# A masked attention layer in 24 pairs of row blocks: the final sum of a pair one step earlier, the row stages of the next pair one step later

## The chip, the core and the metric

The kernel runs on one core of a Trainium2 chip. The metric is the device time of one execution in microseconds; before the change it is 963.51 us, the median of three runs (959.12 to 964.23). TensorE is called PE here, VectorE DVE, ScalarE ACT, GpSimd POOL, and SyncE, whose queue issues all the DMAs, SP.

## The reference

x is 6144 x 128 and adj 6144 x 6144 (int32, sparse); input (6144 x 128) and weight (128 x 128) belong to the layer.

```python
h = maximum(layernorm(x), 0.0)
scores = where(adj > 0, einsum('md,de,ne->mn', h, weight, input), NEG_PAD)
out = x + softmax(scores / 0.07, axis=1) @ input
```

## The kernel before

The rows of x are cut into 48 blocks of 128, taken two at a time: 24 **pairs**. For each pair the kernel makes 2 x 6144 columns of scores, masks them, takes row maxima, exponentiates, and multiplies the probabilities by the input. All matmuls on real data are made of three float16 matmuls (high x high, high x low, low x high).

The work is written out by hand in **steps**. One step is 512 columns of scores of one row block, so a pair has STEPS = 24 of them, and every engine runs its own loop over the same global step G (L296, L375, L500, L585, L748), with g = G mod 24. What an engine does for a pair at an offset from that pair's first step is given by constants (L62 to L73) through `at(G, first, every, count)`. A **unit** is 1024 columns, two steps; a **tile** is 256 columns of both blocks of a pair. Each engine executes its instructions in the order written, and semaphores hold them back; nothing else sets the order. A pair j is in flight for nearly three periods of 24 steps, so in period p the scores of pair p, the product of pair p-1 and the end of pair p-2 lie beside each other.

The stages in the order of the data:

- `row_stats`, `row_moments` (DVE, g = 4 and 5) and `normalise` (POOL, g = 8) make the layer norm of the next pair's rows, h_norm.
- `transpose_h` (PE, L388, at the end of step g = Q_TURN) transposes h_norm with two matmuls (L395) into `ps_ht(j)` (L248), which is a half of one bank of `ps_out`. For j >= 3 it waits for `out_ready >= j - 2` (L393): the other half of that bank holds the transposed output of the pair three before, which `finish` reads.
- `scale_h` (ACT, L524, g = Q_SCALE) makes h_full and h_hi from it (L529, L532); `split_h` (POOL, L351, g = Q_SCALE + 1) makes h_lo. The first score matmul of the next pair, at g = 0, waits for h_lo.
- `scores` (PE, L411): three matmuls per step (L423 to L425) into one of two units of `ps_scores`. At an even step it waits until the unit before the last has been masked.
- `make_mask` (DVE, L677, even steps, L681) turns a unit of adj into 0 or a large negative number; `add_mask` (DVE, L684, odd steps, L698) adds it to the scores and takes the maximum; `row_max` after each block's last unit.
- `exponent` (ACT, L542, L548) works on a unit of one block.
- Half of the tiles are turned by PE (`turn_tile`, L439), and split by ACT into pt_hi (`split_hi`, L540) and by DVE into pt_lo (`split_lo`, L718); the other half is split by POOL (`split_planes`, L365 and L369) and turned by a DMA transpose (`turn_planes`, L282).
- `multiply_tile` (PE, L443, L463 to L465) adds one tile per step to `ps_out[:, j % 2, 0]`. The last one of pair j is at step 24j + 58.
- `copy_out_t` (ACT, L551, at COPY = 60), `turn_out` (PE, L475, L478, at the end of step TURN_OUT = 62) and `finish` (DVE, L727, at FINISH = 64, which is g = 16 two periods later) give the result: two instructions (L733) that read ps_out, scale it, and add x. `finish` increments out_ready. `store_out` (SP, L286) is at FINISH + 1.

In a step DVE goes through: make_mask (even g), row statistics, split_lo (g mod 4 = 0 or 1), add_mask (odd g), finish, invert_sum. PE goes through: scores, turn_tile (g mod 4 = 0 or 1), multiply_tile, turn_out, transpose_h. So before the change `turn_out` of a pair is on PE at the end of g = 14, `finish` on DVE in g = 16 behind that step's make_mask and split_lo, and `transpose_h` on PE at the end of g = 17.

Of the kernel before, what the change touches and what calls it, by code (L numbers as in the profile page):

```python
# [38 lines left out]
def gnn_attention(nc, x, adj, inp, weight, out):  # L39
# [28 lines left out]
    PV_DMA = STEPS + 11  # L68
    COPY = PV_DMA + PER_UNIT * UNITS + 1
    TURN_OUT = COPY + 2  # L70
    FINISH = TURN_OUT + 2
    Q_TURN = 17
    Q_SCALE = 18  # L73
    END = STEPS * PAIRS + FINISH + 1
    SPLIT_V = HALF + 2
    VT_SLOT = 4
# [3 lines left out]
    assert D == P and PAIRS >= 4 and N % UNIT == 0 and N // TILE == STEPS  # L80
    assert FINISH - 2 * STEPS <= Q_TURN < Q_SCALE < STEPS
    assert (PV_DMA - PV_PE) % PER_UNIT == 0 and RB % X_BLOCKS == 0 and UNITS % ADJ_UNITS == 0

    def at(G, first, every, count):

        for j in range(max(0, (G - first) // STEPS - 2), min(PAIRS, (G - first) // STEPS + 1)):
            k, odd = divmod(G - STEPS * j - first, every)
            if odd == 0 and 0 <= k < count:
                yield j, k
# [30 lines left out]
    with ExitStack() as ctx:  # L120
# [132 lines left out]
        def _(sp):  # L253
            def load_x(t):
                if t >= X_RING:
                    sp.wait_ge(out_ready, X_PAIRS * (t - X_RING + 1))
                sp.dma_start(x_in[:, t % X_RING], x.rearrange("(t p b) d -> t p b d", p=P, b=X_BLOCKS)[t]
                             ).then_inc(x_loaded, 16)
# [27 lines left out]
            def store_out(j):  # L286
                sp.wait_ge(out_ready, j + 1)
                sp.dma_start(pairs_of(out)[j // X_PAIRS, j % X_PAIRS], out_sb[:]).then_inc(out_stored, 16)
# [7 lines left out]
            for G in range(END):  # L296
# [9 lines left out]
                if g == 0 and odd == 0 and 1 <= t and X_PAIRS * t < PAIRS:  # L306
                    load_x(t)
                for jj, _ in at(G, FINISH + 1, 1, 1):
                    store_out(jj)
            for jj, _ in at(END, FINISH + 1, 1, 1):  # L310
                store_out(jj)
# [3 lines left out]
        def _(pool):  # L315
# [26 lines left out]
            def normalise(j):  # L342
                deviation(j)
                if j >= 1:
                    pool.wait_ge(ht_ready, j)
                for b in range(2):
                    last = nc.gpsimd.tensor_scalar(h_norm[:, b, :], x_pair(j)[:, b, :], moments[:, b, 0:1],
                                                   rstd[:, b:b + 1], ALU.subtract, ALU.mult)
                last.then_inc(norm_done, 1)

            def split_h(j):  # L351
                pool.wait_ge(h_scaled, 2 * j + 2)
                nc.gpsimd.tensor_tensor(h_lo[:, j % 2, :], h_full[:], h_hi[:, j % 2, :], ALU.subtract
                                        ).then_inc(h_lo_done, 1)
# [20 lines left out]
            for G in range(END):  # L375
# [5 lines left out]
                if g == 8 and j < PAIRS - 1:  # L381
                    normalise(j + 1)
                if g == Q_SCALE + 1 and j < PAIRS - 1:
                    split_h(j + 1)

        @block.tensor
        def _(pe):
            def transpose_h(j):  # L388
                pe.wait_ge(norm_done, j + 1)
                if j == 1:  # L390
                    pe.wait_ge(ut_lo_done, HALF)
                if j >= 3:
                    pe.wait_ge(out_ready, j - 2)  # L393
                for b in range(2):
                    last = nc.tensor.transpose(ps_ht(j)[:, b * P:(b + 1) * P], h_norm[:, b, :], ident[:])  # L395
                last.then_inc(ht_ready, 1)
# [78 lines left out]
            def turn_out(j):  # L475
                pe.wait_ge(out_t_copied, j + 1)
                for b in range(2):
                    last = nc.tensor.transpose(ps_out[:, j % 2, 1, b * P:(b + 1) * P], out_t[:, b * P:(b + 1) * P],  # L478
                                               ident[:])
                last.then_inc(out_turned, 1)  # L480
# [19 lines left out]
            for G in range(END):  # L500
# [16 lines left out]
                for jj, _ in at(G, TURN_OUT, 1, 1):  # L517
                    turn_out(jj)
                if g == Q_TURN and j + 1 < PAIRS:
                    transpose_h(j + 1)  # L520

        @block.scalar
        def _(act):
            def scale_h(j):  # L524

                act.wait_ge(ht_ready, j + 1)
                if j >= 1:
                    act.wait_ge(h_lo_done, j)
                nc.scalar.activation(h_full[:], ps_ht(j), ACT.Relu, scale=H_LIFT / TEMPERATURE).then_inc(h_scaled, 1)  # L529
                if j >= 2:  # L530
                    act.wait_ge(scores_ready, 2 * UNITS * (j - 1))
                nc.scalar.activation(h_hi[:, j % 2, :], ps_ht(j), ACT.Relu, scale=H_LIFT / TEMPERATURE  # L532
                                     ).then_inc(h_scaled, 1)
# [17 lines left out]
            def copy_out_t(j):  # L551
                act.wait_ge(pv_done, last_of[j] + 1)
                if j >= 1:
                    act.wait_ge(out_turned, j)
                nc.scalar.activation(out_t[:], ps_out[:, j % 2, 0, :], ACT.Copy, scale=v_unscale[:, 0:1]
                                     ).then_inc(out_t_copied, 1)
# [28 lines left out]
            for G in range(END):  # L585
# [14 lines left out]
                for jj, _ in at(G, COPY, 1, 1):  # L600
                    copy_out_t(jj)
                if g == Q_SCALE and j + 1 < PAIRS:
                    scale_h(j + 1)

        @block.vector
        def _(dve):
# [63 lines left out]
            def split_v(u):  # L670
                cols = slice(u * UNIT, (u + 1) * UNIT)
                dve.wait_ge(v_hi_done, u + 1)
                nc.vector.scalar_tensor_tensor(out=v_lo[:, cols], in0=v_stage[:, cols], scalar=scale[:, 0:1],
                                               in1=v_hi[:, cols], op0=ALU.mult, op1=ALU.subtract
                                               ).then_inc(v_lo_done, 1)
# [51 lines left out]
            def finish(j):  # L727
                dve.wait_ge(out_turned, j + 1)
                dve.wait_ge(inv_ready, 2 * j + 2)
                if j >= 1:  # L730
                    dve.wait_ge(out_stored, 16 * j)
                for b in range(2):
                    last = nc.vector.scalar_tensor_tensor(  # L733
                        out=out_sb[:, b, :], in0=ps_out[:, j % 2, 1, b * P:(b + 1) * P],
                        scalar=inv_sum[:, j % 2, b:b + 1], in1=x_pair(j)[:, b, :], op0=ALU.mult, op1=ALU.add)
                last.then_inc(out_ready, 1)
# [11 lines left out]
            for G in range(END):  # L748
# [18 lines left out]
                if odd == 0 and 0 <= u < UNITS:  # L767
                    split_v(u)
                for jj, _ in at(G, FINISH, 1, 1):
                    finish(jj)  # L770
# [21 lines left out]
```

## Time and profile before

| | |
|---|---|
| median of 3 runs | 963.51 us (959.12 to 964.23) |
| the profiled execution | 966.11 us, its span 964.2 us |
| PE busy | 919.1 us, 95% |
| DVE busy | 839.6 us, 87% |
| POOL busy | 743.1 us, 77% |
| ACT busy | 541.0 us, 56% |
| granted clock of PE | 0.994 of full speed on average |
| HBM read, written | 157.35 MB, 3.15 MB |

Busy times are of one profiled execution, shares are of its span. Instructions on one engine overlap a little in the records, since the next starts before the one before has drained, and the ends of matmuls are modelled; starts are the safer column. In a timeline row the columns are start, duration, engine, line, operation, tile written and tiles read, shapes and count; a bracket at the end is the idle time of the engine before it and what ended that.

### The profile page before, as it was taken

The numbers are of one execution on the slowest core, as the hardware profiler recorded it, in microseconds if no ns is written. First come the engines' busy times: TensorE is split into PE (matmuls) and PEld (weight loads), VectorE is DVE, ScalarE is ACT, GpSimd is POOL, SyncE is SP. The second block draws the span as 40 slices with busy tenths as digits, with TensorE's granted clock in tenths as the row PEclk, the third lists the DMA queues.
The fourth block names the chain that finished last, engine by engine and source line by source line (L and its number), as shares of the span: only waits on it lengthen the run. The fifth ranks groups of instructions, "written<-read, shape, count | busy, mean of one in ns | idle before, by whom it ended". The sixth has DMA issues, their size and how long they took to land. (4 is left out here: it accounts for less than half of the span.)

```text
span 964.2 us, 19245 instructions
## 1 busy us (share of the span) xinstructions
PE 919.1 (95%) x6507; PEld 662.0 (69%) x6507; DVE 839.6 (87%) x1523; ACT 541.0 (56%) x968; POOL 743.1 (77%) x1374
## 2 busy tenths in 40 slices
PE   5869999999999999999999999999999999999997
PEld 3326777777777777777777777777777777777776
DVE  4899989889988988998898999889988989998873
ACT  4455555555555555555655555655556655556564
POOL 1139879779788788797797887887977978878776
PEclk9989999999999999999999999999999999999999
DMA  9469999999999999999999999999999999999946
GB/s 321 175 215 222 271 248 253 273 245 267 268 253 237 266 264 266 263 238 275 233 261 264 274 235 265 265 247 255 265 281 232 260 269 246 238 269 256 193 93 121
DMA packets 328753, 237.25 MB, mean 246 GB/s; under 512 B 306256, under 2 KB 315600, under 8 KB 316368
## 3 DMA queue, kind: packets, MB, share of 16 engines
q1 hardware_dynamic: 328656, 236.04, 98.2%
q8 instruction: 51, 0.84, 0.4%
q14 instruction: 46, 0.38, 0.2%
HBM read 157.35 MB, written 3.15 MB: 166 GB/s over the span
## 5 line engine op out<-in xcount | busy, mean ns | idle before, releaser
L369 POOL TENSOR_TENSOR planes<-probs,planes 128x256 f16<-128x256 f32 x576 | 406.8, 727 | 0.0
L698 DVE CUSTOM_DVE_ANT_0 probs<-ps_scores,adj_in,s_unscale 128x1024 f32<-128x1024 f32 x288 | 368.2, 1279 | 18.5 <-issue 0.9
L365 POOL CAST planes<-probs 128x256 f16<-128x256 f32 x576 | 256.1, 474 | 155.4 <-issue 142.0
L540 ACT CAST pt_hi<-ps_pt 128x512 f16<-128x512 f32 x288 | 168.1, 584 | 365.4 <-PE ps_pt L439 364.0
L548 ACT ACTIVATE probs<-probs,exp_bias 128x1024 f32<-128x1024 f32 x288 | 331.9, 1152 | 22.4 <-DVE exp_bias L712 22.3
L718 DVE TENSOR_TENSOR pt_lo<-ps_pt,pt_hi 128x512 f16<-128x512 f32 x288 | 197.0, 684 | 76.2 <-ACT pt_hi L540 75.7
L681 DVE TENSOR_SCALAR adj_in<-adj_in 128x1024 f32<-128x1024 int32 x288 | 242.6, 842 | 0.0
L423 PE MATMUL ps_scores<-ut_hi,h_hi 128*128 128x512 f16 x576 | 219.5, 381 | 17.1 <-DVE unit_max L698 12.2
L425 PE MATMUL ps_scores<-ut_hi,h_lo 128*128 128x512 f16 x576 | 219.5, 381 | 0.0
L424 PE MATMUL ps_scores<-ut_lo,h_hi 128*128 128x512 f16 x576 | 219.3, 381 | 0.0
L439 PEld LDWEIGHTS ps_pt<-ident,probs 128*128 128x128 f32 x1152 | 143.4, 141 | 53.2
L439 PE MATMUL ps_pt<-ident,probs 128*128 128x128 f32 x1152 | 172.8, 273 | 0.0
L463 PE MATMUL ps_out<-planes_t,v_hi 128*128 128x256 f16 x576 | 157.0, 273 | 1.7 <-DMA planes_t<-planes 1.7
L463 PE MATMUL ps_out<-pt_hi,v_hi 128*128 128x256 f16 x576 | 157.0, 273 | 0.8 <-DVE pt_lo L718 0.8
L464 PE MATMUL ps_out<-planes_t,v_lo 128*128 128x256 f16 x576 | 157.0, 273 | 0.0
L465 PE MATMUL ps_out<-planes_t,v_hi 128*128 128x256 f16 x576 | 157.0, 273 | 0.0
L465 PE MATMUL ps_out<-pt_lo,v_hi 128*128 128x256 f16 x576 | 157.0, 273 | 0.0
L464 PE MATMUL ps_out<-pt_hi,v_lo 128*128 128x256 f16 x576 | 157.0, 273 | 0.0
L425 PEld LDWEIGHTS ps_scores<-ut_hi,h_lo 128*128 128x128 f16 x576 | 56.6, 98 | 68.7 <-issue 1.3
L423 PEld LDWEIGHTS ps_scores<-ut_hi,h_hi 128*128 128x128 f16 x576 | 56.5, 98 | 37.2 <-DVE unit_max L698 16.1
L463 PEld LDWEIGHTS ps_out<-planes_t,v_hi 128*128 128x128 f16 x576 | 56.4, 98 | 21.5 <-DMA planes_t<-planes 2.2
L463 PEld LDWEIGHTS ps_out<-pt_hi,v_hi 128*128 128x128 f16 x576 | 56.3, 98 | 21.1 <-DVE pt_lo L718 1.0
(67 smaller groups left out, 670.2 us busy)
## 6 DMA issues: line engine op xcount, KB each, us to landing
adj_in<-adj SPq DMA_DIRECT2D x96, 1536.0 KB, 7.3
planes_t<-planes SPq DMA_TRANSPOSE x288, 6.5
x_in<-x SPq DMA_DIRECT2D x6, 512.0 KB, 4.0
probs<-v SPq DMA_DIRECT2D x6, 512.0 KB, 7.3
y<-out_sb SPq DMA_DIRECT2D x24, 128.0 KB, 3.0
w_sb<-w SPq DMA_DIRECT2D x1, 64.0 KB, 3.8
```

Of the source, the lines that this page charges most:

```text
L365: nc.gpsimd.tensor_copy(planes[:, s, 0, :, b, :], p).then_inc(plane_hi_done, 1)
L369: last = nc.gpsimd.tensor_tensor(planes[:, s, 1, :, b, :], p, planes[:, s, 0, :, b, :], ALU.subtract)
L423: nc.tensor.matmul(dst, h_hi[:, j % 2, rows_of], ut_hi[:, cols], start=True, stop=False)
L424: nc.tensor.matmul(dst, h_hi[:, j % 2, rows_of], ut_lo[:, cols], start=False, stop=False)
L425: last = nc.tensor.matmul(dst, h_lo[:, j % 2, rows_of], ut_hi[:, cols], start=False, stop=True)
L439: last = nc.tensor.transpose(ps_pt[:, t % 2, c, b, :], probs[:, slot[j, b, u], col:col + P], ident[:])
L463: nc.tensor.matmul(acc, v_hi[:, v], hi, start=(p == first_of[j] and c == 0), stop=False)
L464: nc.tensor.matmul(acc, v_lo[:, v], hi, start=False, stop=False)
L465: last = nc.tensor.matmul(acc, v_hi[:, v], lo, start=False, stop=(p == last_of[j] and c == CH_TILE - 1))
L548: nc.scalar.activation(piece, piece, ACT.Exp, bias=exp_bias[:, b:b + 1], scale=1.0, accum_out=unit_sum[:, b, u:u + 1]).then_inc(exp_done[b ...
L681: nc.vector.tensor_scalar(adj_in[:, s, t, :].bitcast(F32), adj_in[:, s, t, :], 0.0, MASKED, ALU.is_le, ALU.mult).then_inc(mask_ready, 1)
L698: nc.vector.tensor_tensor_reduce(out=probs[:, slot[j, b, u], :], in0=ps_scores[:, n % 2, :], in1=adj_in[:, n // ADJ_UNITS % ADJ_RING, n % ...
```

## The change

`finish` moves from step 64 of its pair to step 63, `store_out` with it from 65 to 64; `transpose_h` moves from g = 17 to g = 18, `scale_h` from 18 to 19, `split_h` from 19 to 20. The loops run one step less (END). No instruction is added, removed or changed otherwise, and every wait is the same. From `finish` in g = 15 to `transpose_h` in g = 18 there are three steps, where there was one (16 to 17).

```diff
     TURN_OUT = COPY + 2
-    FINISH = TURN_OUT + 2
-    Q_TURN = 17
-    Q_SCALE = 18
+    FINISH = TURN_OUT + 1
+    Q_TURN = 18
+    Q_SCALE = 19
     END = STEPS * PAIRS + FINISH + 1
```

## Rows read from the trace of the kernel before

**Rows 1.** The page: busy times, PE's granted clock, GB/s by slice, the DMA queue.
```profile
PE 919.1 (95%) x6507; PEld 662.0 (69%) x6507; DVE 839.6 (87%) x1523; ACT 541.0 (56%) x968; POOL 743.1 (77%) x1374
...
PEclk9989999999999999999999999999999999999999
...
GB/s 321 175 215 222 271 248 253 273 245 267 268 253 237 266 264 266 263 238 275 233 261 264 274 235 265 265 247 255 265 281 232 260 269 246 238 269 256 193 93 121
...
q1 hardware_dynamic: 328656, 236.04, 98.2%
```

**Rows 2.** Waits of PE, 90 to 930 us: total, times, longest.
```profile
PE ps_out L395 <- DVE out_sb L733: 13.8, 21, 0.7
```

**Rows 3.** Timeline of PE, 424 to 446 us.
```profile
424.07 0.27 PE L465 MATMUL ps_out<-planes_t,v_hi 128*128 128x256 f16 x1
...
424.18 0.38 PE L478 MATMUL ps_out<-ident,out_t 128*128 128x128 f32 x2
...
429.07 0.27 PE L465 MATMUL ps_out<-planes_t,v_hi 128*128 128x256 f16 x1
...
430.00 0.41 PE L395 MATMUL ps_out<-ident,h_norm 128*128 128x128 f32 x2 [0.66 <-DVE out_sb L733]
...
430.25 0.38 PE L423 MATMUL ps_scores<-ut_hi,h_hi 128*128 128x512 f16 x1
...
432.85 0.38 PE L423 MATMUL ps_scores<-ut_hi,h_hi 128*128 128x512 f16 x1
...
445.02 0.38 PE L423 MATMUL ps_scores<-ut_hi,h_hi 128*128 128x512 f16 x1
```

**Rows 4.** Timeline of DVE, 426 to 444 us.
```profile
426.45 1.28 DVE L698 CUSTOM_DVE_ANT_0 probs<-ps_scores,adj_in,s_unscale 128x1024 f32<-128x1024 f32 x1
...
427.67 1.07 DVE L681 TENSOR_SCALAR adj_in<-adj_in 128x1024 f32<-128x1024 int32 x1
...
429.26 0.59 DVE L733 SCALAR_TENSOR_TENSOR out_sb<-ps_out,inv_sum,x_in 128x128 f32<-128x128 f32 x2
429.78 0.67 DVE L718 TENSOR_TENSOR pt_lo<-ps_pt,pt_hi 128x512 f16<-128x512 f32 x1
430.38 1.27 DVE L698 CUSTOM_DVE_ANT_0 probs<-ps_scores,adj_in,s_unscale 128x1024 f32<-128x1024 f32 x1
...
434.04 0.69 DVE L681 TENSOR_SCALAR adj_in<-adj_in 128x1024 f32<-128x1024 int32 x1
434.75 0.69 DVE L718 TENSOR_TENSOR pt_lo<-ps_pt,pt_hi 128x512 f16<-128x512 f32 x1
436.50 0.69 DVE L718 TENSOR_TENSOR pt_lo<-ps_pt,pt_hi 128x512 f16<-128x512 f32 x1 [1.05 <-ACT pt_hi L540]
...
443.60 1.27 DVE L698 CUSTOM_DVE_ANT_0 probs<-ps_scores,adj_in,s_unscale 128x1024 f32<-128x1024 f32 x1
```

**Rows 5.** Timeline of ACT, 430 to 435 us.
```profile
430.45 0.38 ACT L529 ACTIVATE h_full<-ps_out 128x256 f32<-128x256 f32 x1
...
434.14 0.59 ACT L540 CAST pt_hi<-ps_pt 128x512 f16<-128x512 f32 x1 [3.03 <-PE ps_pt L439]
```

**Rows 6.** Timeline of POOL, 426 to 430 us.
```profile
426.89 1.30 POOL L369 TENSOR_TENSOR planes<-probs,planes 128x256 f16<-128x256 f32 x2
428.83 0.74 POOL L365 CAST planes<-probs 128x256 f16<-128x256 f32 x2 [0.64 <-issue]
```

**Rows 7.** Timeline of SP's queue, 424 to 440 us.
```profile
432.44 0.57 SPq L288 DMA_DIRECT2D y<-out_sb  x1
```

**Rows 8.** One period by windows: length, busy PE, PEld, DVE, ACT, POOL, clock, DMA, GB/s.
```profile
400.00:437.78 37.78, 37.12 (x270) 27.12 (x268) 34.03 (x63) 21.60 (x39) 31.04 (x58) 1.00 1.01 255
```

**Rows 9.** The masks (page; their line, ns min/median/max), the planes' DMA transposes to landing.
```profile
L681 DVE TENSOR_SCALAR adj_in<-adj_in 128x1024 f32<-128x1024 int32 x288 | 242.6, 842 | 0.0
...
L681 DVE TENSOR_SCALAR adj_in<-adj_in x288: 682/734/1241, 24.0 to 928.7; 128x1024 f32<-128x1024 int32 x144
...
DMA to landing us min/median/max: 3.0/6.5/9.9
```

## The prediction

> **What bounds the kernel now.** I read the page's head first: PE busy 95% of the span with a granted clock at the top digit (2.4 GHz, the upper level) from the fourth slice on, DVE 87% [rows 1]. So the question is what PE's last 5% is. The view of waits, asked for PE alone from 90 to 930 us, has a single row: the row transposes (L395) wait for the final sum (L733), 21 times, 13.8 us in all, never over 0.7 [rows 2]. In these 840 us PE records no other wait; the waits before 90 us and after 930 us lie in the start (DVE cannot keep up while the projections run) and in the tail. PE's own order sets the pace, and once per pair it stands still at one place.
>
> The timeline of PE shows that place in the pair that I take as the pattern (steps are numbered 0 to 23 in a pair's period) [rows 3]. The last matmul of step 17 starts at 429.07, the first row transpose at 430.00: 0.93 us. Where nothing is waited for, an L465 is followed by such a transpose after 0.11 (424.07 to 424.18). The stall is thus 0.93 - 0.11 = 0.82 us of issue time; the recorded 0.66 is smaller because the last matmul's modelled end hides part of it. On DVE the cause is plain [rows 4]: the sum (429.26, two instructions, 0.59) stands behind step 16's mask (427.67) and its split_lo, and is done at 429.85, and the transposes start 0.15 later. DVE runs with no idle time from before 426.45 to the end of the split_lo at 434.75.
>
> **The change, part by part.**
>
> *The stall goes.* After the change PE passes from step 17 to step 18 at 429.07 + 0.11 = 429.18. Steps 18 and 19 last 1.30 each ((432.85 - 430.25) / 2), so the transposes come at 429.18 + 1.30 = 430.48, cost the same 0.25 (430.00 to 430.25), and step 20 starts at 430.48 + 0.25 + 1.30 = 432.03 instead of 432.85: 0.82 earlier. The sum now follows step 15's add_mask directly (starts 426.45; the next instruction starts at 427.67), so it runs from 427.67 to 428.26. The transposes find it done 2.1 us before they need it [rows 3, 4]. Either half alone would be enough by these rows: with only the sum moved, 428.26 + 0.15 against 429.18; with only the row stages moved, 430.00 against 430.48. The sum's other input, turn_out, is at 424.18, long before.
>
> *What the moved sum puts back.* It is queued ahead of step 16's mask and split_lo, which come 0.52 later (429.78 - 429.26). Nobody needs them sooner: PE multiplies that tile three steps on. From step 17's split_lo on, DVE's order and content are as before, so split_lo still starts at 429.78 and add_mask at 430.38: cost 0. On SP, store_out moves from step 17 to 16; it keeps its place behind the step's transposes (L282), as step 17 has no other DMA, and it is issued at 432.44, 2.6 us after the sum: it does not move [rows 7]. On POOL, split_h goes from step 19 to 20, and steps 19 and 20 hold no planes there (tiles of DMA stand at g mod 4 = 1 and 2): order unchanged, cost 0.
>
> *What the later transposes put back.* On PE they are moved past step 18's three score matmuls and one multiply. On ACT scale_h keeps its place, since step 19 holds nothing else there, but its wait ends later: transposes at 430.48, done about 430.9, against ACT free at 430.45. ACT stands about 0.45 and finishes about 431.6; the split_hi queued behind it starts at 434.14 now after 3.03 us idle, and at 433.3 then: hidden, and even without that cover the cost were 0.45 on ACT, which is busy 56% of the span [rows 1, 5]. The transposes also need h_norm (POOL makes it from step 8 on) and the scores need h_lo at step 0, five steps after.
>
> *What is late next.* PE must wait at an even step for the add_mask of three steps before. Step 20 needs the one at 430.38 + 1.27 = 431.65; PE comes at 432.03 (before: 432.85), so 0.38 is left of 1.20. After that DVE is resynchronised: its split_lo of step 21 waits 1.05 for pt_hi now (436.50). With pt_hi 0.82 earlier it wants to start at 435.68, and DVE is free after the split_lo of 434.75, at 435.35 (0.60 on, as from 429.78 to 430.38): 0.33 remains, so everything from step 21 on shifts by the whole 0.82, the thin place at step 4 (add_mask 443.60 + 1.27 = 444.87 against PE 445.02) included [rows 3, 4]. No other engine is late.
>
> DVE's margin hangs on the masks (L681), 0.68 to 1.24 us for one shape [rows 9]. The mask of step 16 took 1.07 at 427.67, while POOL's L369 ran from 426.89 to 428.19, and POOL then idled 0.64 until 428.83 [rows 4, 6]. Its new start, 427.67 + 0.52 = 428.19, falls in that hole. The Trainium skill (SBUF — State Buffer, "SBUF: two separate sides") says that VectorE's two-port modes and GpSimd take one port pair in turn, each for a whole instruction. The trace agrees: the masks beside an idle POOL take the least (434.04 in the same period: 0.69). By the rule the mask drops to about 0.7 and the 0.38 at step 20 grows to about 0.75; without it, 0.38 stays. The sum is the same either way, and the rule is also what the slower rival below is made of.
>
> *The sum.* 21 stalls x 0.82 = 17.2 us; as recorded, 21 x 0.66 = 13.8, which is the low bound of this term. I take 17.2, since starts are recorded and ends are modelled. Period 37.78 becomes 36.96. Start and tail do not change: the row transposes of the second and third pair wait for no sum, and after the last one only shifted work follows. The profiled execution took 966.11 (span 964.2), so 948.9 for it. The median is 963.51, 2.6 less, and carries the same 21 stalls: 963.51 - 17.2 = 946.3.
>
> **The rivals.**
>
> *DVE takes over part of it.* For it: DVE fills 34.03 of 37.78 us per period [rows 8], and 0.38 and 0.33 are thin. If the masks at steps 16, 18 and 20 (1.07, 1.12, 0.69) all took 1.24, DVE would be free for step 21 at 435.35 + 0.17 + 0.12 + 0.55 = 436.19, 0.51 after pt_hi; step 4's 0.15 of slack covers a little, and 0.36 per pair comes back as a wait on L423. Gain 0.46 x 21 = 9.7: 954. Against: step 16's mask gets a better place, not a worse one.
>
> *DMA holds the pace.* The queue's packets fill 98.2% of 16 engines' span, 1.01 in a steady period [rows 1, 8]. If that were a full resource, the period could not fall, PE would wait for planes_t (L463) instead, and the time stays 963.5. Against: no such wait in the steady stretch [rows 2], 255 GB/s there against 321 in the first slice, and transposed planes land after 6.5 us, 9.9 at most [rows 9], while their use comes ten steps (some 15 us) after the issue step. The Trainium skill (Perfetto Trace Analysis, "Identifying the Most-Contended Engine") says too that occupancy misleads for the 16 DMA engines; no row here settles it, and the rates and landings above decide.
>
> *Slower.* The shorter stretch between steps 17 and 21 puts DVE and POOL in a new phase, and the masks start to meet POOL's instructions every time. Masks at 1.24 instead of the mean 0.842 [rows 9] cost 0.40 x 12 = 4.8 per period; DVE then needs 34.03 + 4.8 = 38.8 and becomes the bound: 1.05 x 21 = 22 us more, 985. It decides from 3.75 / 12 = 0.31 per mask on; up to there it only eats the gain. Against: POOL waits for ACT's exponents, and those follow PE, so all three engines shift together from step 20 on.
>
> **How the numbers follow.** The full gain 0.76, its own range 942 to 950; DVE takes half 0.12 (954); no gain, by DMA or because the wait stays for a reason I do not see, 0.07 (963); slower 0.05 (985). 0.5%, 4.8 us, is what a measurement can tell from no change; the runs shown spread over 959.12 to 964.23. The first two cases lie beyond it, less a little for a partial gain that ends short: faster 0.87, same 0.08, slower 0.05. The range 941 to 956 takes in the first two: low end 959.12 - 17.2 = 941.9, a little below; high end 954 with 2 us of spread.
>
> **What would show it.** In the changed kernel: no row L395 <- L733 in PE's waits; row transposes 36.96 apart; the sum right after an add_mask; ACT idle about 0.45 before L529; the idle time before step 21's split_lo cut from 1.05 to between 0.2 and 0.7; the mask after the sum near 0.7. Wrong if L423 <- L698 appears in the steady stretch (DVE), L463 <- planes_t (DMA), or masks grow throughout (slower).

## The result and the profile after

| | median us | range |
|---|---|---|
| before, beside the changed kernel's first runs | 963.87 | 959.12 to 965.27 |
| changed | 951.05 | 947.72 to 952.05 |
| ratio | 0.987 | 95% interval 0.9827 to 0.9912 |

The changed kernel is faster by 1.3%. The forecast was 946.3 us with a range of 941 to 956. The profiled execution of the changed kernel took 947.72 us, its span 945.9.

The head of its page answers to [rows 1]: PE rose from 95% to 97%. Its busy time fell from 919.1 to 913.0: the modelled ends of matmuls had counted 0.18 us of each stall as busy (37.12 a period before, 36.94 now), and the first 90 us hold 1.5 us less (64.43 before, 62.93 now).

```profile
PE 913.0 (97%) x6507; PEld 662.5 (70%) x6507; DVE 831.0 (88%) x1523; ACT 541.4 (57%) x968; POOL 744.4 (79%) x1374
...
PEclk9999999999999999999999999999999999999999
...
q1 hardware_dynamic: 328656, 236.04, 101.7%
```

PE's waits between 90 and 915 us, where [rows 2] had 13.8 us on L395, are an empty list. The timeline of PE at the same place in the period, columns as in [rows 3]:

```profile
421.69 0.27 PE L465 MATMUL ps_out<-planes_t,v_hi 128*128 128x256 f16 x1
421.80 0.38 PE L423 MATMUL ps_scores<-ut_hi,h_hi 128*128 128x512 f16 x1
...
422.99 0.27 PE L465 MATMUL ps_out<-planes_t,v_hi 128*128 128x256 f16 x1
423.10 0.38 PE L395 MATMUL ps_out<-ident,h_norm 128*128 128x128 f32 x2
423.32 0.38 PE L423 MATMUL ps_scores<-ut_hi,h_hi 128*128 128x512 f16 x1
...
424.62 0.38 PE L423 MATMUL ps_scores<-ut_hi,h_hi 128*128 128x512 f16 x1
...
866.62 0.38 PE L395 MATMUL ps_out<-ident,h_norm 128*128 128x128 f32 x2
```

Step 17 goes over into step 18 after 0.11 us, the row transposes come 0.11 behind step 18's last multiply, and cost 0.22. The transposes of the fourth pair start at 127.61 and those of the last at 866.62: 20 periods with a mean of 36.95, all but one of 36.93 or 36.94 (that one, before 645.0, is 37.21; the trace of before has one of 38.06 at the same place). The spans differ by 18.3 us: 16.9 lie in these 20 periods, 0.8 in the 21st stall ahead of them, and the remaining 0.6 in the start, where the granted clock from 60 to 90 us was 0.96 before and is 1.00 now.

The timeline of DVE around the same place, which answers to [rows 4]:

```profile
417.71 0.69 DVE L681 TENSOR_SCALAR adj_in<-adj_in 128x1024 f32<-128x1024 int32 x1
418.53 1.28 DVE L698 CUSTOM_DVE_ANT_0 probs<-ps_scores,adj_in,s_unscale 128x1024 f32<-128x1024 f32 x1
...
419.74 0.61 DVE L733 SCALAR_TENSOR_TENSOR out_sb<-ps_out,inv_sum,x_in 128x128 f32<-128x128 f32 x2
420.26 1.17 DVE L681 TENSOR_SCALAR adj_in<-adj_in 128x1024 f32<-128x1024 int32 x1
421.36 1.30 DVE L718 TENSOR_TENSOR pt_lo<-ps_pt,pt_hi 128x512 f16<-128x512 f32 x2
422.57 1.27 DVE L698 CUSTOM_DVE_ANT_0 probs<-ps_scores,adj_in,s_unscale 128x1024 f32<-128x1024 f32 x1
...
428.27 0.69 DVE L718 TENSOR_TENSOR pt_lo<-ps_pt,pt_hi 128x512 f16<-128x512 f32 x1 [0.63 <-ACT pt_hi L540]
```

This period is one of six. In the other 15 of the 21 the mask of step 14 is long and the mask behind the sum short, as in the next one (DVE, then POOL):

```profile
454.65 1.25 DVE L681 TENSOR_SCALAR adj_in<-adj_in 128x1024 f32<-128x1024 int32 x1
...
457.24 0.61 DVE L733 SCALAR_TENSOR_TENSOR out_sb<-ps_out,inv_sum,x_in 128x128 f32<-128x128 f32 x2
457.76 0.68 DVE L681 TENSOR_SCALAR adj_in<-adj_in 128x1024 f32<-128x1024 int32 x1
```
```profile
456.46 1.30 POOL L369 TENSOR_TENSOR planes<-probs,planes 128x256 f16<-128x256 f32 x2
```

In both kinds the sum stands right behind an add_mask, and the period is 36.93 or 36.94. In the period around 423, step 20 of PE (424.62) comes 0.78 us after the add_mask it needs (422.57 + 1.27 = 423.84), and 0.63 us of idle time are left before step 21's split_lo; in the 15 the two are 0.73 and 0.63. ACT waits 0.45 us in front of scale_h, as its timeline shows (in [rows 5] it did not wait):

```profile
423.52 0.38 ACT L529 ACTIVATE h_full<-ps_out 128x256 f32<-128x256 f32 x1 [0.45 <-PE ps_out L395]
```

A period by windows, to set beside [rows 8]: PE fills it, DVE's work in it fell by 0.38 us.

```profile
400.00:436.94 36.94, 36.94 (x270) 27.18 (x268) 33.65 (x63) 21.61 (x39) 31.14 (x58) 1.00 1.07 263
```

### The profile page after: what moved, and what is told of

It is laid out like the page before. It is cut to its first block and busy times, and to the rows that moved or that the text cites. A ratio compares the mean times of both kernels' runs of the same rounds, so it can differ in the third digit from the quotient of the medians.

```text
span 945.9 us, 19245 instructions
## 1 busy us (share of the span) xinstructions
PE 913.0 (97%) x6507; PEld 662.5 (70%) x6507; DVE 831.0 (88%) x1523; ACT 541.4 (57%) x968; POOL 744.4 (79%) x1374
## 5 line engine op out<-in xcount | busy, mean ns | idle before, releaser
L369 POOL TENSOR_TENSOR planes<-probs,planes 128x256 f16<-128x256 f32 x576 | 410.5, 734 | 0.0
L423 PE MATMUL ps_scores<-ut_hi,h_hi 128*128 128x512 f16 x576 | 218.7, 380 | 18.8 <-DVE unit_max L698 13.9
L681 DVE TENSOR_SCALAR adj_in<-adj_in 128x1024 f32<-128x1024 int32 x288 | 236.1, 820 | 0.0
L425 PE MATMUL ps_scores<-ut_hi,h_lo 128*128 128x512 f16 x576 | 218.6, 379 | 0.0
L425 PEld LDWEIGHTS ps_scores<-ut_hi,h_lo 128*128 128x128 f16 x576 | 56.4, 98 | 68.1 <-issue 0.3
L423 PEld LDWEIGHTS ps_scores<-ut_hi,h_hi 128*128 128x128 f16 x576 | 56.3, 98 | 38.2 <-DVE unit_max L698 16.6
```

The costliest lines, as they stand in the source:

```text
L369: last = nc.gpsimd.tensor_tensor(planes[:, s, 1, :, b, :], p, planes[:, s, 0, :, b, :], ALU.subtract)
L423: nc.tensor.matmul(dst, h_hi[:, j % 2, rows_of], ut_hi[:, cols], start=True, stop=False)
L425: last = nc.tensor.matmul(dst, h_lo[:, j % 2, rows_of], ut_hi[:, cols], start=False, stop=True)
L681: nc.vector.tensor_scalar(adj_in[:, s, t, :].bitcast(F32), adj_in[:, s, t, :], 0.0, MASKED, ALU.is_le, ALU.mult).then_inc(mask_ready, 1)
```

## The experiments

**The changed kernel again.**

> The changed kernel once more, beside the kernel before on the same chip, to size the gain. Theory (the removed stall is the whole gain): the period of the row transposes falls from 37.78 to 36.94 us as in the two traces, 21 x 0.84 = 17.6 us, so the medians of five rounds should differ by 16 to 19 us. Rival (part of the gain is given back in the start, or the profiled execution of before was an unlucky one): the medians differ by 11 to 14 us as the first four runs did (963.87 against 951.05), and the spans with the granted clock of each run tell where it went.

Measured: 947.98 us (947.39 to 949.55) against 965.6 (964.9 to 966.9); ratio 0.9821, interval 0.9807 to 0.9834: 17.6 us, the size of the theory. So the first four runs' 12.8 us were not the size of the removed stall as my profile of before had it. Both kernels have executions at more than one level of time; the experiments below look for the reasons. In this run's profile the mask behind the sum takes 0.68 or 0.69 in all 21 periods, and step 20 comes 0.75 to 0.78 us after its add_mask.

**Only the sum is moved** (the edit is that against the changed kernel).

```diff
-    Q_TURN = 18
-    Q_SCALE = 19
+    Q_TURN = 17
+    Q_SCALE = 18
```

> Only the final sum is moved up (step 63); the row stages stay at steps 17, 18 and 19. Theory (each half is enough): the sum ends about 1.4 + 0.6 us after step 16 starts on PE, and the transposes want to start at the end of step 17, over 0.7 us later; no wait on L395, period 36.94, time equal to the changed kernel within 1 us, ACT without its 0.45 us idle before L529. Rival (three steps are needed): a wait on L395 of 0.1 to 0.5 us is left, period 37.0 to 37.4, time 2 to 9 us above the changed kernel.

Measured: 951.16 us (947.94 to 952.84), ratio 0.9844, interval 0.9826 to 0.9862. PE's waits have no row on L395. ACT does not wait before L529.

**Only the row stages are moved** (again against the changed kernel).

```diff
-    FINISH = TURN_OUT + 1
+    FINISH = TURN_OUT + 2
```

> Only the row stages are moved back (steps 18, 19, 20); the final sum stays at step 64. Theory (each half is enough): the sum ends at 429.85 on the time axis of the kernel before and the transposes want to start at 430.48, 0.48 us after they may; no wait on L395, period 36.94, time equal to the changed kernel within 1 us. Rival (0.48 us is not kept, because DVE falls back when PE no longer waits for it): a wait of 0.1 to 0.5 us is left, 2 to 9 us above the changed kernel.

Measured: 949.49 us (947.41 to 951.8), ratio 0.9835, interval 0.9817 to 0.9852; no row on L395 either. Each half alone takes the whole wait away. The medians, of the kernel with the sum alone and of that with the row stages alone, lie 3.2 and 1.5 us above the changed kernel's, yet each kernel's fastest run is within 0.6 us of it. In both traces most steady periods are 36.94, and some between 349 and 611 us are 37.1 to 38.3 (in the second also one of 37.28 before 312). PE's waits from 90 to 915 us, first of the kernel with the sum alone, then of that with the row stages alone, give what is there instead:

```profile
PE ps_out L463 <- DMA planes_t<-planes: 2.8, 3, 1.1
```
```profile
PE ps_out L463 <- DMA planes_t<-planes: 2.9, 5, 0.9
```

These are waits for transposed planes, the sign of the DMA rival, which shared a chance of 0.07. Either kernel's profiled execution was among the longer of its own (952.43 and 951.8). The runs with a bigger ring and with less and more of adj, below, ask where they come from.

**The row stages one step earlier than before** (against the kernel before).

```diff
-    Q_TURN = 17
-    Q_SCALE = 18
+    Q_TURN = 16
+    Q_SCALE = 17
```

> The kernel before with the row transposes and the two stages behind them one step earlier (16, 17, 18), the final sum at step 64 as before: the transposes now stand at the end of the same step as the sum. Theory (the wait is for the sum's place in DVE's order, and PE's stall goes straight into the period): the stall grows from 0.82 to 430.00 - 427.44 = 2.56 us, 1.74 x 21 = 36.5 us slower than before, about 1000 us, period 39.5. Rival (DVE runs behind PE and makes good part of it, so that a stall costs less than its length): 5 to 25 us slower.

Measured: 1030.45 us (1028.93 to 1031.5), ratio 1.0671, interval 1.0657 to 1.0686: 65 us slower, not 36.5. The timeline of PE shows both halves of this.

```profile
450.34 0.27 PE L465 MATMUL ps_out<-pt_lo,v_hi 128*128 128x256 f16 x1
...
452.99 0.66 PE L395 MATMUL ps_out<-ident,h_norm 128*128 128x128 f32 x2 [2.38 <-DVE out_sb L733]
453.44 0.63 PE L423 MATMUL ps_scores<-ut_hi,h_hi 128*128 128x512 f16 x1
453.87 0.63 PE L424 MATMUL ps_scores<-ut_lo,h_hi 128*128 128x512 f16 x1
...
455.79 0.42 PE L464 MATMUL ps_out<-planes_t,v_lo 128*128 128x256 f16 x1
456.00 0.32 PE L465 MATMUL ps_out<-planes_t,v_hi 128*128 128x256 f16 x1
456.16 0.27 PE L463 MATMUL ps_out<-planes_t,v_hi 128*128 128x256 f16 x1
```

The issue stall is 452.99 - 450.34 - 0.11 = 2.54, as worked out (2.56). Behind it the matmuls of 512 columns start 0.43 apart instead of 0.22: PE runs at the lower of its two levels (1.2 GHz) until about 456.1. A window inside this stretch shows the granted clock (third column from the end) at half:

```profile
453.20:456.00 2.80, 2.80 (x11) 1.81 (x11) 0.00 (x0) 0.18 (x1) 2.58 (x6) 0.50 1.03 275
```

The periods show the price: where the clock stays up they are 39.50, which is 37.78 + 1.72, the theory's figure; where it falls most are 41.18, 1.68 more (a few 41.0 to 41.1). The clock fell behind 17 of the 21 stalls, and 21 x 1.72 + 17 x 1.68 = 64.7 of the 65 us. The added stall therefore goes one for one into the period, and a recorded wait of 2.38 us costs PE's clock as well in most periods, while the 0.66 of before never did in the steady stretch. The Trainium skill (TensorE: Matmul & The Clock Gate, "Part 1: The HAM clock gate") says that the throttled state is the default and activity releases it. The trace agrees: the half level stands behind a wait, and the full one is back while PE is busy.

**More work on DVE**, behind the final sum: one and three instructions, then three in three places. The edit of the first:

```diff
+    EXTRA = {15: 1}
...
+                    nc.vector.tensor_reduce(load_sink[:, k:k + 1], ut_hi[:, :BANK], AX_X, ALU.max)
...
                 for jj, _ in at(G, FINISH, 1, 1):
                     finish(jj)
+                if 2 <= j < PAIRS and g in EXTRA:
+                    extra(EXTRA[g])
```

> The changed kernel with one more DVE instruction behind the final sum of steps 15 from the third pair on: a maximum over 128 x 512 float16 of a tile that no longer changes, into a sink, about 0.55 us. Theory (DVE's room between steps 15 and 21 is local: in the trace of the changed kernel 0.78 us are left at step 20, 424.62 against 423.84, and 0.63 us of idle time before step 21's split_lo): absorbed, period 36.94, no wait on L423. Rival (DVE was at its limit once PE ran faster): period 37.1 to 37.5.

Measured: 947.29 us, one run; steady periods 36.94 but for one of 37.48 with a wait for planes; no wait on L423. The timeline of DVE shows where the extra 0.6 us went. (Lines are two or six further down in this kernel: L683 is the mask, L720 split_lo, L739 the sum; L731 is the extra one.)

```profile
419.71 0.61 DVE L739 SCALAR_TENSOR_TENSOR out_sb<-ps_out,inv_sum,x_in 128x128 f32<-128x128 f32 x2
420.23 0.68 DVE L731 TENSOR_REDUCE load_sink<-ut_hi 128x1 f32<-128x512 f16 x1
420.82 0.69 DVE L683 TENSOR_SCALAR adj_in<-adj_in 128x1024 f32<-128x1024 int32 x1
...
427.69 0.69 DVE L720 TENSOR_TENSOR pt_lo<-ps_pt,pt_hi 128x512 f16<-128x512 f32 x1 [0.16 <-ACT pt_hi L542]
```

The mask of step 14 is long in this period (1.23), so the one to compare with is that around 457 above. The mask behind the sum takes 0.69, as there. The extra 0.59 comes out of the room: step 20's falls from 0.73 to 0.16 (its add_mask, 422.62 + 1.27, against PE at 424.05), the idle time before step 21 from 0.63 to 0.16.

> Three more such DVE instructions behind the final sum, about 1.6 us in all. Theory (local room): the 0.63 us before step 21 and the 0.15 us of slack at step 4 are used up, and 0.8 to 1.0 us per pair come back as PE waits on L423 for L698; period 37.7 to 38.0, some 18 us above the changed kernel. Rival (only DVE's idle time over the whole period counts, 36.94 - 33.65 = 3.3 us): absorbed, period 36.94.

Measured: 968.65 us, one run, with periods of 37.52 or 38.15, in no fixed order. PE's waits from 130 to 870 us, all of them (L425 is the first score matmul here, L700 the add_mask):

```profile
PE ps_scores L425 <- DVE unit_max L700: 14.9, 20, 1.0
```

> The same three DVE instructions, but one each behind steps 0, 8 and 15. Theory (local room; 0.58 us idle before the split_lo of step 1, 0.73 before that of step 9, 0.63 before that of step 21): nearly all absorbed, period 36.94 to 37.2, a little lost at step 1 where the chain over the row maximum has 0.15 us. Rival (work counts wherever it stands): as with the three together.

Measured: 949.58 us, one run; steady periods of 36.94, four of 37.2 to 37.7, with waits for planes (three, 1.0 us in all) and none for DVE. The same three instructions cost some 20 us in one place and at most some 2 us in three places (1.6 above the changed kernel's median, less than its own runs spread). DVE's room is local, and its idle time over a period (3.3 us) says little.

**Eight slots for the planes instead of six.**

```diff
-PLANE_RING = 6
+PLANE_RING = 8
```

> The changed kernel with 8 instead of 6 slots for the planes and their transposes. In two of the timed kernels the profiled execution had some periods of 37.1 to 38.3 us instead of 36.94, with PE waits on L463 for transposed planes (0.25 to 1.14 us) between 380 and 575 us and POOL waiting for a slot. Theory (with the shorter period the DMA transposes are now and then late, and the ring, whose slot comes free two steps before it is wanted, passes the delay on): such periods become rarer or go; 946 to 949 us, at most 2 us below the changed kernel. Rival (the transposes themselves land late, whatever the ring): no difference.

Measured: 947.83 us (947.23 to 953.63) against 960.43 for the kernel before beside it, ratio 0.988, interval 0.9857 to 0.9904. Two of six runs are at 951.04 and 953.63, so a bigger ring does not remove the slower executions, as the rival had it. The profiled execution (947.52) was one without late planes, so what happened in those two stays open.

**A third less of adj, a sixth more of adj**, in the changed kernel. The first leaves the third unit of most loads out, so most of a third of the mask is not adj's.

```diff
-                sp.dma_start(adj_in[:, s].rearrange("p t n -> p (t n)"),
-                             blocks_of(adj)[block // X_BLOCKS, block % X_BLOCKS, :, first:first + ADJ_UNITS * UNIT]
+                loaded = ADJ_UNITS if k < ADJ_RING else ADJ_UNITS - 1
+                sp.dma_start(adj_in[:, s, :loaded].rearrange("p t n -> p (t n)"),
+                             blocks_of(adj)[block // X_BLOCKS, block % X_BLOCKS, :, first:first + loaded * UNIT]
```

> The changed kernel with a third of most adjacency loads left out (the third unit of a slot keeps old data, so the output is not the reference's). Theory (the executions of the changed kernel at 950 to 953 us, beside the common 947 to 948, are those in which DMA transposes land late for PE, because the DMA engines have little room): with a third less of adj to move, all executions lie at 947 to 948 and no steady period is above 36.94 but for one of 37.2. Rival (the late transposes come from POOL or from SP's order): the spread stays.

Measured: 947.4 us (946.33 to 948.47); no wait of PE between 130 and 870 us, every steady period 36.93 or 36.94 but the one of 37.22. No slower execution is among the four, but none was among the four of the changed kernel's second set either (947.39 to 949.55), so these runs do not tell whether less of adj removes them.

The second reads 512 more columns behind every such load, once the extra load before it has landed:

```diff
+                if k > ADJ_RING:
+                    sp.wait_ge(extra_loaded, 16 * (k - ADJ_RING))
+                if k >= ADJ_RING:
+                    sp.dma_start(extra_in[:], blocks_of(adj)[block // X_BLOCKS, block % X_BLOCKS, :, first:first + EXTRA_WORDS]
+                                 ).then_inc(extra_loaded, 16)
```

> The changed kernel with 512 more adjacency columns read per load into a sink, a sixth more of adj. Theory (DMA is the next limit, a few per cent away): PE waits on L463 for planes_t in many steady periods, 10 to 60 us slower than the changed kernel. Rival (DMA has room, the share of 1.06 to 1.12 in the windows means nothing): as the changed kernel, within 3 us.

Measured: 988.14 us (986.19 to 992.06), 40 us above the changed kernel, with periods of 37.4 to 40.3 from 165 us on. The waits, PE's and one of POOL's (L472 is the multiply here, L374 POOL's first cast), 130 to 870 us:

```profile
PE ps_out L472 <- DMA planes_t<-planes: 31.8, 34, 1.8
```
```profile
POOL planes L374 <- DMA planes_t<-planes: 40.9, 27, 2.7
```

The windows from 200 to 860 us, with less of adj, of the changed kernel, and with more of adj (last two columns: DMA share, GB/s):

```profile
200.00:860.00 660.00, 659.89 (x4788) 485.13 (x4786) 600.25 (x1109) 385.69 (x697) 555.56 (x1019) 1.00 0.92 206
```
```profile
200.00:860.00 660.00, 659.89 (x4789) 485.19 (x4787) 600.10 (x1108) 386.41 (x698) 555.17 (x1019) 1.00 1.09 265
200.00:860.00 660.00, 629.86 (x4523) 455.80 (x4522) 566.88 (x1047) 365.26 (x661) 527.21 (x963) 1.00 1.09 277
```

With a third less of adj the rate is 206 GB/s and PE never waits; the changed kernel moves 265; with a sixth more, 277 GB/s is what the engines deliver and PE waits for the rest. So the changed kernel lies within 277 / 265 - 1 = 5% of a rate at which PE already waits in most periods. That is an estimate of its room and not a measured limit, since the extra loads change the mix of transfers. The share is 1.09 in the changed kernel's trace without a late plane, in the two with late planes (sum alone 1.10, row stages alone 1.09) and in the one that is held back all the time, so the share does not tell them apart.

**The kernel before, with a profile.**

> The kernel before itself, with a profile. Nine executions of it beside the first four experiments took 964.9 to 966.9 us, eleven beside the next four 959.9 to 964.0, on the same chip. Theory (the stall has two sizes, because the mask of step 14 and POOL's instruction beside it differ in start by 0.02 to 0.07 us only, and the one that comes second waits: 1.23 us for the mask before, 0.69 after): in a profile of an execution near 960 some periods are shorter than 37.78, down to 37.2, and the waits on L395 sum to less than 13.8. Rival (start, tail or clock differ): all periods are 37.78 and the 5 us lie before the third pair or after the last.

Measured: 958.69 us (956.26 to 960.94), and 958.37 for the kernel before that ran beside it; the profiled execution took 957.85. Its row transposes are 37.22 or 37.81 apart (with one 37.19 and one 37.51), and PE's waits from 130 to 870 us are

```profile
PE ps_out L395 <- DVE out_sb L733: 3.4, 5, 0.7
```

so the stall is large in five periods only. First a period with the large stall (POOL, DVE, PE; the first POOL row is the second instruction of a pair, shown by itself):

```profile
422.15 0.67 POOL L369 TENSOR_TENSOR planes<-probs,planes 128x256 f16<-128x256 f32 x1
422.77 1.21 POOL L365 CAST planes<-probs 128x256 f16<-128x256 f32 x2
```
```profile
422.12 1.25 DVE L681 TENSOR_SCALAR adj_in<-adj_in 128x1024 f32<-128x1024 int32 x1
...
426.32 0.59 DVE L733 SCALAR_TENSOR_TENSOR out_sb<-ps_out,inv_sum,x_in 128x128 f32<-128x128 f32 x2
```
```profile
426.10 0.27 PE L465 MATMUL ps_out<-planes_t,v_hi 128*128 128x256 f16 x1
427.06 0.41 PE L395 MATMUL ps_out<-ident,h_norm 128*128 128x128 f32 x2 [0.68 <-DVE out_sb L733]
```

and then the next period, with the small one:

```profile
459.34 1.81 POOL L369 TENSOR_TENSOR planes<-probs,planes 128x256 f16<-128x256 f32 x2
459.97 1.18 POOL L369 TENSOR_TENSOR planes<-probs,planes 128x256 f16<-128x256 f32 x1
```
```profile
459.93 0.69 DVE L681 TENSOR_SCALAR adj_in<-adj_in 128x1024 f32<-128x1024 int32 x1
...
463.54 0.59 DVE L733 SCALAR_TENSOR_TENSOR out_sb<-ps_out,inv_sum,x_in 128x128 f32<-128x128 f32 x2
```
```profile
463.91 0.27 PE L465 MATMUL ps_out<-planes_t,v_hi 128*128 128x256 f16 x1
464.28 0.41 PE L395 MATMUL ps_out<-ident,h_norm 128*128 128x128 f32 x2
```

At step 14 the mask of DVE and an instruction pair of POOL meet. In the first period the mask comes second and takes 1.25; in the second it comes first, takes 0.69, and the second instruction of POOL's pair takes 1.18 instead of 0.67 (the pair 1.81 instead of 1.30). The recorded starts of mask and instruction are 0.03 apart in the first (422.12, 422.15) and 0.04 in the second (459.93, 459.97). The sum follows 0.55 us earlier against PE, and the issue stall is 464.28 - 463.91 - 0.11 = 0.26 instead of 427.06 - 426.10 - 0.11 = 0.85. The difference, 0.59, is that of the periods. There is no exception in the two profiles: here the stall is small behind all 16 masks of 0.69 and large behind all five of 1.25, and in the profile at 966.11 all 21 masks take 1.22 to 1.24 and all 21 stalls are 0.81 to 0.83. If 965.6 is the level with all 21 large, all small would be 965.6 - 21 x 0.59 = 953.2, and 960.4 and 958.5 would be mixtures. That is an estimate from the two profiles: no profile of a run near 960 was taken, no run forces the order at step 14, and why the executions taken together keep to one level stays open.

## Why the prediction was right, and where it was not

*The stall as the bound, its cause and its removal*: right. The wait on L395 is gone, nothing takes its place in the steady stretch of the changed kernel's profiles, and the two traces differ in period by 0.84 where the sum had 0.82 (the other 0.02 are the transposes, 0.22 instead of 0.25). 20 periods of before from 127.75 to 883.67 took 755.92, of the changed kernel 739.01. The run with the row stages one step earlier shows the same path the other way: 1.72 us more of stall, 1.72 us more of period, until the clock falls as well.

*Each half alone is enough*: right, by two kernels. Of the three steps between sum and transposes, two are enough.

*Costs put at nothing*: right. SP, POOL and ACT gave no wait to PE; ACT's idle time before scale_h is 0.45 us, as worked out, and gone when only the sum is moved.

*The mask behind the sum drops to 0.7*: right in most periods. It takes 0.68 in 15 of 21 in the changed kernel's first profile, and 0.68 or 0.69 in all 21 both in its second and in that with the sum alone. The room at step 20 is 0.73 and 0.75 in the changed kernel's two profiles, where the prediction had some 0.75. Where the sum keeps its old place (the row stages alone), the room is 0.37 there and 0.32 before step 21 in the undisturbed periods, the 0.38 and 0.33 that the prediction had without the shorter mask. In the other six the mask takes 1.16 or 1.17. The prediction did not see that the order at step 14 is itself undecided. There before's mask had come second, as in each of its 21 periods:

```profile
425.09 1.23 DVE L681 TENSOR_SCALAR adj_in<-adj_in 128x1024 f32<-128x1024 int32 x1
```

In the six it comes first (0.69), so the sum ends 0.56 sooner against PE, and the mask of step 16 starts 0.6 us before POOL's pair ends (419.58 + 1.30 = 420.88) and waits. What the Trainium skill says (SBUF — State Buffer, "SBUF: two separate sides"), one at a time and each for a whole instruction, and the traces agree in both kinds. In the changed kernel neither kind costs time, as nobody waits for the sum any more.

*The size*: against 965.6 the gain is 17.6 and was forecast at 17.2. Against the median of before on record it was 12.8. The term at fault is "21 stalls x 0.82", as applied to the median, which, I wrote, "carries the same 21 stalls". A stall is 0.8 or 0.26, by who comes first at step 14, and the profile that I had was of the slowest execution (966.11), with the large one in all 21 periods; a median of 963.5 then holds a few small ones (an estimate: (965.6 - 963.5) / 0.59, some three or four). The spread of 959.12 to 964.23 in the given times was the sign of it, and I took it for noise.

*The DMA rival*: I took it for nothing in the sum, since there was "no such wait in the steady stretch". As a bound of the period it does not hold. As an occasional wait it does in two profiles, at 952.43 and 951.8, whose late periods add up to 3.7 and 4.7 us. Three of the changed kernel's first four runs lie there too (950.47 to 952.05). Of the 4.8 us between 946.3 and 951.05, 3.1 lie between the changed kernel's two medians (947.98 and 951.05); the other 1.7 belong to the size of the stalls. No profile of one of the changed kernel's own slower executions exists; that late planes make them is inferred from equal times with the half-changed kernels and is not shown.

*Start and tail do not change*: the tail held, the start is 0.6 us shorter in the profile.

*Luck*: the same sum, started from the kernel before's later medians of 960.43 and 958.69, would have given 943.2 and 941.5, while the changed kernel stays near 948. That the forecast came as near as it did is owed in part to given times near the upper level.

*The slower rival*: masks did not grow. Their mean fell from 842 to 820 ns.

## What to carry to other kernels

Here an engine that was full but for one wait per period gained the issue gap times the periods, and the gap had to be read from starts, not from the recorded idle time (0.82 against 0.66; the small stall of 0.26 has no recorded idle time at all). A wait that hangs on another engine's queue position can be taken away from either side, and one step was enough here; price the moved work by the room in the very stretch between two points of resynchronisation, not by an engine's idle share. When the given times have two levels, ask for the wait that could have two sizes before taking one profile's size for all runs. The same holds for periods: count a mask or a wait over all periods of a trace before calling one period the rule; the period around 423 alone would have called the forecast of the mask wrong.

## What the runs showed of the hardware

- A DVE mask and a POOL instruction of L369 that start together run one behind the other: the mask takes 0.69 us when first and 1.22 to 1.25 when second, POOL's pair 1.81 and 1.30. The order flips between periods of one execution. In the profiles of before (both) and of the changed kernel (the first), the mask came second wherever POOL's recorded start lay 0.03 us or less behind its own, and first from 0.04 on.
- PE's granted clock fell to 0.50 (1.2 GHz) behind 17 of 21 recorded waits of 2.4 us (some 1.68 us each), and behind none of the 21 of 0.66.
- A DMA share of 1.09 of the 16 engines was seen both with and without a standing shortage; 277 GB/s, with these transposes in the mix, was the highest mean over 660 us (206, 265 and 277 in three kernels).
